# Local attention layers: inverse roots of the norms by a power on Pool; halves' order, padding and SBUF moves changed

**Profile.** The page is one execution under the profiler, slowest core; times in us unless marked ns, Lnnn a source line. Parts: engine busy times, 40 slices in busy tenths (PEclk is TensorE's granted clock), DMA queues, the critical chain, the costliest instruction groups (busy, mean ns, idle before and its releaser), DMA issues. The chain is left out here.

```text
span 944.1 us, 12225 instructions; the slowest of 8 cores (937.8 to 944.1 us)
## 1 busy us (share of the span) xinstructions
PE 758.0 (80%) x4248; PEld 470.5 (50%) x4248; DVE 459.9 (49%) x1147; ACT 389.3 (41%) x839; POOL 99.9 (11%) x115
## 2 busy tenths in 40 slices
PE   5719798998875899879977484789985988998597
PEld 2418233333324787665645132546654755665365
DVE  3717787773133455644075534256661214666222
ACT  2500264566353334321232242566663416766331
POOL 0014000000000000000000000333220012432000
PEclk9955699999987999778999887899998988999799
DMA  8485590000040000001000080500000000000000
GB/s 242 137 188 77 71 209 26 2 1 3 0 135 1 1 1 1 1 2 44 1 1 1 15 252 0 190 1 2 1 1 1 0 1 1 1 1 1 1 1 28
DMA packets 29516, 38.78 MB, mean 41 GB/s; under 512 B 4952, under 2 KB 19928, under 8 KB 29328
## 3 DMA queue, kind: packets, MB, share of 16 engines
q1 hardware_dynamic: 29456, 38.01, 16.0%
HBM read 31.98 MB, written 5.92 MB: 40 GB/s over the span
## 5 line engine op out<-in xcount | busy, mean ns | idle before, releaser
L740 ACT ACTIVATE ca_pt<-ca_p_s 128x512 f32<-128x512 f32 (+3 forms) x192 | 79.6, 498 | 93.2 <-PE ca_p_s L650 79.1
L621 PE MATMUL ca_p<-ca_ks,ca_qs 96*128 96x512 bf16 (+3 forms) x152 | 53.4, 370 | 36.0 <-PEq L94 24.6
L758 DVE CUSTOM_DVE_ANT_0 ca_kept<-ca_p,g_mqk 128x256 f32<-128x256 f32 (+3 forms) x98 | 45.4, 489 | 34.9 <-POOL ca_mp L592 22.2
L647 PE MATMUL ca_p_s<-ca_qs,ca_ks 99*128 99x512 bf16 (+3 forms) x192 | 52.2, 341 | 2.3 <-DMA ca_qs<-ca_mt 2.1
L621 PEld LDWEIGHTS ca_p<-ca_ks,ca_qs 96*128 96x128 bf16 x152 | 15.6, 108 | 73.9 <-issue 29.3
L1523 ACT ACTIVATE lo_pr<-lo_p_s,lo_nm 128x256 f32<-128x256 f32 x80 | 37.0, 474 | 35.5 <-DVE lo_nm L1591 35.5
L659 PE MATMUL ca_p_o<-ca_pt,ca_vg 128*32 128x512 f32 (+3 forms) x384 | 41.6, 506 | 1.2 <-DVE ca_osb L785 0.7
L761 DVE TENSOR_REDUCE ca_mp<-ca_p 128x1 f32<-128x512 f32 x54 | 35.5, 682 | 10.8 <-PE ca_p L621 10.3
L1591 DVE TENSOR_REDUCE lo_nm<-lo_p_s 128x2 f32<-128x512 f32 x40 | 25.8, 686 | 29.3 <-PE lo_p_s L1406 29.3
L2147 DVE SCALAR_TENSOR_TENSOR ml_hh<-ml_p_a,g_ml_vec,ml_ge 128x320 f32<-128x320 f32 x24 | 13.2, 551 | 50.9 <-ACT ml_ge L2114 50.9
L1362 PE MATMUL lo_p_q<-lo_gx,g_lo_wq 128*128 128x128 f32 x176 | 26.5, 314 | 13.7 <-POOL lo_gx L1338 13.7
(11 more groups left out here) (333 smaller groups left out, 1690.5 us busy)
## 6 DMA issues: line engine op xcount, KB each, us to landing
part_dram<-sp_part SPq DMA_DIRECT2D x12, 256.0 KB, 5.4
g_ml_w<-in_mlp_w_dram SPq DMA_DIRECT2D x2, 1536.0 KB, 15.4
ca_qs<-part_dram SPq DMA_DIRECT2D x18, 128.0 KB, 6.3
ca_ks<-part_dram SPq DMA_DIRECT2D x18, 128.0 KB, 9.3
v_dram<-sp_v SPq DMA_DIRECT2D x2, 1024.0 KB, 7.0
g_wmod<-in_wmod_dram SPq DMA_DIRECT2D x1, 1536.0 KB, 10.0
ca_vg<-v_dram SPq DMA_DIRECT2D x3, 512.0 KB, 11.8
g_tab<-in_tab_dram SPq DMA_DIRECT2D x1, 1536.0 KB, 12.9
```

The lines of the kernel that those rows point to most:

```text
L621: pe.matmul(bank[:, 0:c1 - c0], qs[r][0:R0, j, t * P:(t + 1) * P], ks[r][0:R0, j, c0:c1], start=True, stop=True).then_inc(s_s1, 1)
L647: ins = pe.matmul(p_s[j][:, c0:512], ks[u][0:R0 + 3, j, kt * P:(kt + 1) * P], qs[u][0:R0 + 3, j, n * 512 + c0:(n + 1) * 512], start=True, ...
L740: act.activation(pt[:, st % 2, j, c0:512], p_s[j][:, c0:512], ACT.Exp).then_inc(s_ex, 1)
L758: ins = dve.tensor_tensor_reduce(kept[:, n % 2, 0:c1 - c0], bank[:, 0:c1 - c0], mqk[:, 512 - (c1 - c0):512], 1.0, -3.0e38, ALU.add, ALU.ma ...
```

**Starting point.**

| | before |
|---|---|
| median of 3 runs (lowest to highest) | 946.99 us (943.6 to 949.05) |
| profiled execution, its own time | 945.88 us |
| its span (slowest core), all cores | 944.1 us (937.8 to 944.1) |
| PE, DVE, ACT, POOL busy | 758.0, 459.9, 389.3, 99.9 us |
| mean granted clock of TensorE | 0.89 |
| window stages | about 590 to 700 and 780 to 875 us |

**Computes.**

```python
def _layer(x, wqkv, qs, ksc, wo, lg, lb, w1, b1, w2, b2):   # twice, 8 heads of 64, windows of 128
    h = shift_token(x)
    q, k, v = split_heads(h @ wqkv)
    q = q / clip(norm(q), 1e-12) * qs
    k = k / clip(norm(k), 1e-12) * ksc
    q, k = rotary_xpos(q, k)          # q*cos*scale + rotate_half(q)*sin*scale; k with 1/scale
    o = local_attention(q, k, v)      # softmax over own and previous window, causal
    x = x + o @ wo
    h = layernorm(shift_token(x)) * lg + lb
    a, g = split(h @ w1 + b1)
    return x + (a * gelu(g)) @ w2 + b2
```

**Modification.** In the split stage q and k of the first group go from SBUF straight into the tiles of the causal stage, v is written there in place, and the end of the stage no longer waits for the second block's saves. The remaining modulation products become five 512-wide rows in the score loop of the causal stage. In the window stage q and k are laid out in halves of heads (32 rows of 4 heads), so that the rotation needs no product, one product with `blk32` sums the squares of q and k together, the inverse root is a power on Pool, and all scores of a window are computed in one go from 32-row products. The own tokens of an even core are shifted by `PAD` = 124, the first window of the last layer has 4 queries, and the last MLP works on 516 tokens.

```diff
+FEW = 4
+PAD = WIN - FEW
+LAST = OWN - PAD
 split stage, sync queue
+                    for c, q in enumerate((QP, KP)[h]):
+                        if q == p:
+                            sp.dma_start((g["qs"], g["ks"])[h][0][A_HD * c:A_HD * (c + 1), :, tok], part[i][0:64, p, 2 * h, :])\
+                              .then_inc((g["s_first"], g["s_second"])[i], 16)
                     sp.dma_start(g["part_dram"][p, :, half[h], tok], part[i][:, p, half[h], :])
...
-                sp.wait_ge(s_out, SAVES * NBLK)
-                load_group(sp, g, 0, NBLK - 1, NBLK, g["s_second"])
-                sp.wait_ge(s_late, 16 * (len(g["late_loads"]) + 1))
+                sp.wait_ge(g["s_saved"][0], SAVES)
+                sp.wait_ge(g["s_first"], GROUP_LOADS)
 causal stage, tensor engine
                     first_pass(*divmod(x, NU))
-                    if 4 <= x < 44 and x % 2 == 0:
-                        mod_part((x - 4) // 2)
+                    if x == 7:
+                        pe.wait_ge(g["s_late"], 16 * (len(g["late_loads"]) + 1))
+                        for b in range(5):
+                            mod_row(b, (p_m, p_o)[b // 4])
+                    if x == 27:
+                        mod_turn()
 window stage, Pool
                     for x in range(2):
+                        pool.wait_ge(s_sq, upto(i, 2, x + 1))
+                        pool.wait_ge(s_ss, i)
+                        pool.tensor_tensor(sqs[:, x, :], sq[:, x, A], sq[:, x, Bh], ALU.add).then_inc(s_sp, 1)
...
+                    pool.wait_ge(s_n, i + 1)
+                    pool.tensor_tensor(n2[:, :, :], n2[:, :, :], mhalf[:, :]...to_broadcast([P, 2, 256]), ALU.pow).then_inc(s_rn, 1)
 window stage, tensor engine
-                def squares(i, x):
-                    pe.matmul(p_ss[:, :], g["blk64"][:, :], sq[:, x, :], start=True, stop=True).then_inc(s_ss, 1)
-                def turn(i, x):
-                    pe.matmul(p_ro[:, :], g["rot64"][:, :], xe[:, x, :], start=True, stop=True).then_inc(s_ro, 1)
+                def squares(i):
+                    pe.matmul(p_ss[:, :], g["blk32"][:, :], sqs[:, :, :].rearrange("p x n -> p (x n)"), start=True, stop=True).then_inc(s_ss, 1)
...
+                    for r in range(RN):
+                        for ab in range(2):
+                            for b in range(4):
+                                ins = pe.matmul(p_s[0:nq(i), b, r * KW:r * KW + kw], qt[own, 2 * ab + r, last], kt[own, 2 * ab + r, 0:nk(i), :],
+                                                start=False, stop=last_one, tile_position=(32 * b, 0))
...
                     if attend:
-                        scores(i, 1)
                         transposes(i, 0)
                     if more:
-                        squares(n, 0)
                         project_k(n)
                     if attend:
                         transposes(i, 1)
+                        values(i, 0)
                     if more:
-                        squares(n, 1)
-                        turn(n, 0)
+                        squares(n)
...
 window stage, ACT
-                    act.activation(n2[:, :, :], n2[:, :, :], ACT.Ln, scale=float(2 ** LN_SHIFT)).then_inc(s_rn, 1)
-                    act.activation(n2[:, :, :], n2[:, :, :], ACT.Exp, scale=-0.5, bias=g["bias"][:, 1:2]).then_inc(s_rn, 1)
 window stage, DVE
+                    dve.scalar_tensor_tensor(tb[:, x, A]..., xe[:, x, Bh]..., -1.0, t_, ALU.mult, ALU.mult)
+                    dve.tensor_tensor(tb[:, x, Bh]..., xe[:, x, A]..., t_, ALU.mult).then_inc(s_rt, 1)
...
+                        norms(n)
+                        rotated(n, 1)
                     if attend:
                         turned(i, 2)
                     if more:
-                        rotated(n, 1)
                         finish(n, 0)
                         finish(n, 1)
-                        maxima(n, 0)
+                        maxima(n)
 build
-            mlp_stage(nc, g, d, f"ml{layer}")
+            mlp_stage(nc, g, d, f"ml{layer}", (0, PAD)[layer], (OWN, LAST)[layer] // 2)
```

More of the change, by code:

```diff
@@ L320, in split_stage @@
         f, r1, r2 = (s.sb(n, [P, 4, NB]) for n in ("f", "r1", "r2"))
-        part = [s.sb(f"part{i}", [P, 3, 4, NB], BF16) for i in two]
-        v = [s.sb(f"v{i}", [P, NTB, A_H, 32]) for i in two]
+        part, vg, cz = [s.sb("part0", [P, 3, 4, NB], BF16), g["part1"]], g["vg"], g["cz"]
         p_x = [s.ps(f"p_x{k}") for k in range(4)]
@@ L326, in split_stage @@
         pm = p_x[3]
[L327 to L330, removed]
+        names = "c load zero exp cs mm mod x mean xc sq var l rs v hn px fe c1 r1 c2 r2 c3 ini pv ve".split()
+        (s_cl, s_load, s_zero, s_exp, s_c, s_mm, s_mod, s_x, s_mean, s_xc, s_sq, s_var, s_l, s_rs, s_v, s_hn, s_px, s_fe,
+         s_c1, s_r1, s_c2, s_r2, s_c3, s_ini, s_pv, s_ve) = (s.sem(x) for x in names)
         half = [slice(0, 2), slice(2, 4)]
@@ L371, in _ @@
                 pool.memset(g["bias"][:, 1:2], 0.5 * LN_SHIFT * LN2).then_inc(s_zero, 1)
-                for i in two:
-                    pool.memset(v[i][:, :, :, A_HD:A_HD + 1], 1.0).then_inc(s_ini, 1)
-                    pool.memset(v[i][:, :, :, A_HD + 1:32], 0.0).then_inc(s_ini, 1)
+                for r in range(A_G):
+                    pool.memset(vg[r][:, :, :, A_HD:A_HD + 1], 1.0).then_inc(s_ini, 1)
+                    pool.memset(vg[r][:, :, :, A_HD + 1:32], 0.0).then_inc(s_ini, 1)
+                pool.memset(cz[:, :, :], 0.0).then_inc(s_ini, 1)
+                pool.wait_ge(s_ini, 2 * A_G + 1)
             @block.tensor
@@ L458, in values @@
                     dve.wait_ge(s_pv, 2 * i + n + 1)
[L459 to L462, removed]
+                    t = i * NTB + 2 * n
+                    for r in range(A_G):
+                        own = bv[:, r * 64:(r + 1) * 64].rearrange("p (o h e) -> p o h e", o=1, e=A_HD).to_broadcast([P, 2, 4, A_HD])
+                        ins = dve.tensor_tensor(vg[r][:, t:t + 2, :, 0:A_HD],
+                                                p_v[n][:, :].rearrange("p (q d) -> p q d", q=2)[:, :, r * 64:(r + 1) * 64]
+                                                .rearrange("p q (h e) -> p q h e", e=A_HD), own, ALU.add)
                     ins.then_inc(s_ve, 1)
@@ L550, in causal_stage @@
         osb = s.sb("osb", [P, 2, 512])
-        kept = s.sb("kept", [P, 2, 512])
+        mrow, kept = (g["Y"][:, k, 0:1024].rearrange("p (a b) -> p a b", a=2) for k in range(DK))
         rq, rqe = s.sb("rq", [P, 4, 4]), s.sb("rqe", [P, 4, 4, 32])
@@ L622, in first_pass, with mod_row, mod_turn @@
                               start=True, stop=True).then_inc(s_s1, 1)
[L624 to L631, removed]
+                def mod_row(b, bank):
+                    w, at, c = (g["wmod0"], 512 + 512 * b, 0) if b < 2 else (g["wmod1"], 512 * (b - 2), DK)
+                    row = slice(32 * (b % 4), 32 * (b % 4) + 32)
+                    for k in range(DK):
+                        ins = pe.matmul(bank[row, :], g["cz"][:, c + k, :], w[:, k, at:at + 512], start=(k == 0), stop=(k == DK - 1),
+                                        tile_position=(0, row.start))
+                    ins.then_inc(s_mod, 1)
+                def mod_turn():
+                    pe.wait_ge(s_mr, 2)
+                    for q in range(4):
+                        pe.transpose(p_m[:, q * P:(q + 1) * P], mrow[:, 0, q * P:(q + 1) * P], g["ident"][:, :])
+                    for q in range(4):
+                        ins = pe.transpose(p_o[:, q * 32:(q + 1) * 32], mrow[0:32, 1, q * P:(q + 1) * P], g["ident"][0:32, 0:32])
+                    ins.then_inc(s_mrt, 1)
                 def turn_maxima(r):
-                    pe.wait_ge(s_mc, 2)
                     pe.wait_ge(s_on, 2 * max(0, r - 1) + (r > 0))
@@ L732, in _ @@
                 act.preload_act_table_set("exp_and_others")
+                act.wait_ge(s_mod, 4)
+                act.activation(mrow[:, 0, :], p_m[:, :], ACT.Copy).then_inc(s_mr, 1)
+                act.wait_ge(s_mod, 5)
+                act.activation(mrow[0:32, 1, :], p_o[0:32, :], ACT.Copy).then_inc(s_mr, 1)
                 for r in range(NR):
@@ L1301, in window_stage @@
         YL, Z = g["YL"], g["Z"]
-        sq, xe, n2, ta, tb = (s.sb(n, [P, 2, 512]) for n in ("sq", "xe", "n2", "ta", "tb"))
-        p_ss, p_ro = s.ps("p_ss"), s.ps("p_ro")
-        p_k, p_w = p_q, p_v
+        sq, xe, ta, tb = (s.sb(n, [P, 2, 512]) for n in ("sq", "xe", "ta", "tb"))
+        sqs, n2 = (s.sb(n, [P, 2, 256]) for n in ("sqs", "n2"))
+        gam8, mhalf = s.sb("gam8", [P, 2]), s.sb("mhalf", [P, 1])
+        p_k, p_w, p_ss = p_q, p_v, p_v
+        A, Bh = slice(0, 256), slice(256, 512)
         def windows(body):
@@ L1320, in halves, with few, nq, nk @@
             return t.rearrange("p (m n) -> p m n", m=HM)
+        def few(i):
+            return skip == 0 and i == 0
+        def nq(i):
+            return FEW if few(i) else WIN
+        def nk(i):
+            return 1 if few(i) else KW // P
```

(143 more changed lines are left out.)

212 lines of the change are left out of this document (98 added, 114 removed).

**Effect.** The kernel now needs 93.8% more time.

| | before | after |
|---|---|---|
| median | 948.02 us (4 runs, 943.6 to 949.48) | 1836.13 us (4 runs, 1836.03 to 1903.62) |
| ratio of the times | | 1.938 (95% interval 1.930 to 1.947) |
| span of the slowest core | 944.1 us | 1834.4 us |
| POOL busy | 99.9 us | 1023.8 us |
| PE, DVE, ACT busy | 758.0, 459.9, 389.3 us | 739.1, 456.1, 338.0 us |

The kernel is nearly twice as slow. The granted clock is given as a share of TensorE's full speed, 2.4 GHz.

The account below looks back on a forecast made before the run. The prediction took the matrix engine as nearly the bound in the local attention windows. From 947 us it added 30 for ten windows and took off 8, 10 and 4 elsewhere, giving 955 us, range 918 to 990.

Parts of the forecast that it names:

- The step that failed: In each local attention window, the power on Pool was estimated at twice an addition's 1.26 us, so 2.5 us.
- Its place in the chain: In each window: clamp, second rotation, its addition, power, two products and all scores at once, one behind the other.
- A window without the power: Local attention: about 19.6 us per window if the power is left out; about 22 with it, against 19.07 before.
- PE's relief: Per window, two rotation products and one of two sums of squares leave the matrix engine, 2.8 us.
- The gains elsewhere: Outside the windows: net 8 us before the causal attention, 10 in the last MLP, about 4 in the last layer.
- the five long modulation rows: In the causal stage's score loop: they make DVE wait and give back about 7 of 15 us gained.
- the last MLP with its norms: Last MLP, 258 columns per block instead of 320: 9 us less in products and 1 in norms.
- The first window of the last layer: Last layer's window stage: keeping only four queries in this window saves about 4 us.
- The forecast of the direction: Whole kernel: slower 0.48, faster by over 0.5% 0.42, within 0.5% 0.10.

**Why the prediction was wrong.**

**The main cause of the result is the power on Pool.** It ran eleven times, 81.93 us each, 901.2 us in all, and nearly all of it lay in PE's way: PE stood still 809.2 us before ten rounds of scores and 81.1 us behind the first power. With logarithm and exponential put back on ACT and all else of the change kept, the kernel took 930.6 us instead of 1836.13, and the kernel before about 948.

**The step that failed** is one mis-sized term: the power was put at twice an addition of the same engine, "my estimate is twice that, 2.5 us". It took 81.93 us, 33 times the estimate. The addition's row (1.26 us for 512 elements) shows what two reads, one cheap operation and a write cost on Pool; it says nothing about an operation that is not cheap there. With the operation alone changed from power to product, the same instruction took 1.04 us; with a quarter, half and all of 1024 elements the power took 41.13, 81.93 and 163.22 us. That is a straight line of 159 ns per element with less than half a microsecond beside it. The prediction said that the power's duration was in no row, and still ended its range at 990 us, which leaves a power no more than about 6 us (990 less 930 without it, over ten windows). The upper end should have been left as wide as that gap.

The Trainium skill, GPSIMD Engine Reference, section 3.1 (Elementwise — side-by-side cycle accounting), has a two-input addition at about 2.6 cycles per element on this engine; at the 1.2 GHz that it uses there that makes an estimate of 1.1 us for 512 elements. The addition at 1.26 us and the product at 1.04 us lie close to it. The power, at 159 ns per element, does not follow that figure.

**Its place in the chain was right, the rest of the window only nearly.** The prediction put clamp, second rotation, addition, power, two products and all scores one behind the other, and so they run in the changed kernel: the power from 993.91 to 1075.84, the products to 1077.33, the scores from 1077.43. PE stood still 80.75 us, from 996.68 on: the first 2.8 us of the power ran beside its projection of v and its value products, and the two DVE products behind the power added 1.6. A window without the power was forecast at 19.6 us (the terms named for it, 11.5, 0.7, 0.7, 1.26, 1.6 and 3.3, make 19.1). With a product of 1.04 us in the power's place it took 19.76, and with the roots on ACT, 0.6 us behind the addition, also 19.76. That the forecast is so near is luck in part, for in the windows of those two kernels the scores do not wait for the chain through the roots: with the roots on ACT k is ready at 644.80 and the scores start at 645.44, behind PE's own products. In the changed kernel 102.60 less PE's wait of 80.75 leave 21.85, 2.1 more than 19.76. That is the clock: while Pool computes the power PE waits and its clock is granted at 0.54, and right behind it four mask products and 32 score passes take 1.87 and 3.19 us where they take 1.04 and 2.01 at full clock, 2.0 more together.

**PE's relief was right and worth nothing.** 2.8 us of products per window were to go. With the roots on ACT PE was busy 15.58 us of 20 instead of 18.35 of 19, yet the windows lay 19.76 us apart instead of 19.07. The old windows were bound by PE. In the new ones PE stands still three times: 1.71 us for a DVE copy queued behind the clamp and the second rotation, 0.96 us until ACT has scaled q, and 1.51 us before the first value products (by the code, for a copy that ACT makes after squaring and scaling k). From the first ACT instruction of the first window stage to the first mean behind it the time went from 125.6 to 133.3 us, 7.7 more. Of these 4.0 lie before the stage's first scores (30.6 us before, 34.7 with the roots on ACT), where windows are prepared with no attention beside them: PE stood still 12.1 us there instead of 9.7, and the granted clock was 0.66 instead of 0.89. The rest lies in the windows. The prediction had no term for the 4.0 us.

**The gains elsewhere were there, of another split.** At the start 8 us net were forecast: 15 from moving q and k directly within SBUF, less 7 given back by the five long modulation rows in the causal stage. In the changed kernel the causal stage began 13.9 us earlier, and the first window stage still 16.2 us: the 7 us were not lost. The five rows took PE 5.0 us in all, from 54.75 to 59.80. PE had stood still 10.6 us before the causal stage instead of 24.6, and the granted clock between 45 and 110 us was 0.68 where it had been 0.51; which of these did most was not taken apart. For the last MLP with its norms 10 us were forecast, and 8.0 came. With the roots on ACT the balance of the stages closes: 18.0 us gained ahead of the first window stage and 8.5 from the last MLP on, 7.7 and 2.9 lost in the two window stages, 0.3 in the MLP between them; together 15.6, and the span is 15.7 shorter (944.1 to 928.4). The first window of the last layer, with four queries instead of 128, was to save about 4 us. With the roots on ACT its stage needed 37.7 us up to the output product of that window, where the kernel before needed 40.9; the rest of the new order is in these 3.2 us, and the four queries were not isolated.

**The forecast of the direction** gave slower a chance of 0.48, on a sum of 8 us more. The sign came out, the size did not. Without the power's 2.5 us in ten windows that sum was 930 us, and 930.6 was measured once the roots were back on ACT. That agreement is luck: 18.0 us were gained ahead of the window stages instead of 8, 8.5 from the last MLP on instead of 10, and 10.6 lost in the two window stages instead of about 1 (5 for ten windows, less 4 for the four queries).

**What to carry to other kernels.**

An operation that no row of the kernel contains has no price, and a row of another operation on the same engine is no bound for it: run it once alone, at two sizes, before it enters a chain. Moving work off an engine pays only if that engine was the bound; here 2.8 us per window went off the busiest engine, and the window still grew by 0.7 us, because in the new order this engine waits for copies and scalings of the others. When many edits arrive together, take back the suspect alone first: here it turned a kernel at 1836 us into one that beats the old.

**What the runs showed of the hardware.**

- A power of two f32 operands on Pool takes 159 to 161 ns per element of a partition over 128 partitions: 41.13, 81.93 and 163.22 us for 256, 512 and 1024. The eleven executions in the changed kernel, each on other data, lie between 81.926 and 81.947 us, so these data did not matter. The exponent was -0.5 throughout; others were not tried, nor was a power on another engine.
- Logarithm, a table load and exponential over the same 512 elements took 2.6 us on ACT together (0.63, 1.28, 0.72), all but the last 0.6 us beside DVE's rotation and Pool's addition. A second table load of 1.28 us per window lay where ACT had nothing to do.
- A DVE product of two SBUF operands lost time beside Pool. Timeline of the kernel with the roots on ACT:

```profile
653.58 0.43 DVE L1608 SCALAR_TENSOR_TENSOR lo_tb<-lo_xe,g_tab 128x256 f32<-128x256 f32 x1 [0.19 <-ACT lo_xe L1534]
...
653.62 1.51 POOL L1388 TENSOR_TENSOR lo_ta<-lo_xe,g_tab 128x512 f32<-128x512 f32 x1
...
653.92 1.50 DVE L1610 TENSOR_TENSOR lo_tb<-lo_xe,g_tab 128x256 f32<-128x256 f32 x1
...
660.73 0.42 DVE L1610 TENSOR_TENSOR lo_tb<-lo_xe,g_tab 128x256 f32<-128x256 f32 x1
```

The second DVE instruction, a product of two SBUF operands, takes 1.50 us, to 655.42, when it meets Pool's instruction (to 655.13), and the same line takes 0.42 when it does not. The Trainium skill, SBUF — State Buffer, section SBUF: two separate sides, says that a DVE instruction with two SBUF inputs and a Pool instruction that reads SBUF exclude each other for a whole instruction; by this rule, the trace agrees.
